# Seven attention tiles instead of eight before the expert stage of a fused attention and expert kernel

## What was changed

EARLY goes from 8 to 7, so that tile 7 (512 columns wide) is taken behind the pairs. The banks of the score tiles are numbered anew, and the two banks of the up product are exchanged. On TensorE a transpose of tile 4's probabilities and the value product of tile 3 now stand behind the transposes of the first two gathered rows and ahead of the load of the pair numbers. The scaling of batch 1's attention (finish_attention(1)) moves from pair step 3 to the place behind the maximum of tile 12.

```diff
-        up_bank = bank[0:2]
+        up_bank = [bank[1], bank[0]]
...
-        EARLY = 2 * TB
+        EARLY = 2 * TB - 1
...
+        def score_at(n):
+            return score_bank[n % 3 if n < EARLY else (n - EARLY + 2) % 3]
...
@@ VectorE
             def attend(n, first, end):
...
+                if n == NT - TB:
+                    finish_attention(1)
...
-            mask_zeros(EARLY - 1)
-            find_max(EARLY - 1)
             load_pairs(0)
             copy_up(0)
...
-                if n == 3:
-                    finish_attention(1)
@@ TensorE
                 if t == 0:
-                    pe.wait_ge(masked_ready, EARLY - 2)
+                    pe.wait_ge(masked_ready, EARLY - 1)
...
             for t in range(AHEAD):
                 transpose_row(t)
+            attend(DRAIN[-4], 0, EARLY)
             load_pairs(0)
...
-                if n in DRAIN:
+                if n in DRAIN and n >= 0:
                     attend(DRAIN[n], 0, EARLY)
```

More of the change, by code:

```diff
@@ L231, in rowsT_at @@
             return rowsT_bank[t % 2][:, t // 2 % TB * P:(t // 2 % TB + 1) * P]
-        assert EARLY % 3 == 2
+        assert EARLY % 3 == 1
+        def score_at(n):
+            return score_bank[n % 3 if n < EARLY else (n - EARLY + 2) % 3]
         CHUNK = 4
@@ L726, in mask_zeros @@
                     dve.wait_ge(masked_ready, n - 1)
-                v.tensor_scalar(pen[:, n % 2, 0:w], score_bank[n % 3][:, 0:w], 0.0, MASKED,
+                v.tensor_scalar(pen[:, n % 2, 0:w], score_at(n)[:, 0:w], 0.0, MASKED,
                                 ALU.is_equal, ALU.mult).then_inc(pen_ready, 1)
@@ L735, in find_max @@
                     dve.wait_ge(probT_psum, n - 3)
-                v.tensor_tensor_reduce(prob[:, n % 4, 0:w], score_bank[n % 3][:, 0:w], pen[:, n % 2, 0:w],
+                v.tensor_tensor_reduce(prob[:, n % 4, 0:w], score_at(n)[:, 0:w], pen[:, n % 2, 0:w],
                                        -SCALE, -SCALE * MAX_FLOOR, ALU.add, ALU.min, neg_max[:, n:n + 1]
@@ L981, in scores @@
                     pe.wait_ge(zT_ready[b], 1)
-                m.matmul(score_bank[n % 3][:, 0:w], zT[:, n * P:(n + 1) * P], xnT[:, b * S:b * S + w],
+                m.matmul(score_at(n)[:, 0:w], zT[:, n * P:(n + 1) * P], xnT[:, b * S:b * S + w],
                          start=True, stop=False)
-                m.matmul(score_bank[n % 3][:, w - P:w], ident_bf[:, :], causal[:, :], start=False, stop=True
+                m.matmul(score_at(n)[:, w - P:w], ident_bf[:, :], causal[:, :], start=False, stop=True
                          ).then_inc(score_psum, 1)
```

## The computation

```python
xn = layernorm(x)
q, k, v = xn @ WQ.T, xn @ WK.T, xn @ WV.T
scores = (q @ k.T) * 128 ** -0.5                      # per batch, 512 x 512
masked = where(tril(scores) == 0, -inf, scores)
s = softmax(masked) @ v
xr = rms_norm(xn, scale)
ids = argmin(dist2(xr, centroids))                    # one of 8 experts for each token
for e in range(8):
    a, g = split(xr @ up_w[e])
    y = (a * silu(g)) @ down_w[e]
    out = where(ids == e, y, out)
x = x + s * silu(out + xn)                            # the feed-forward's skip is xn
```

## The kernel as it stood

| | |
|---|---|
| median of 3 runs | 94.77 us (93.6 to 94.87) |
| time of the profiled execution | 93.39 us |
| span of the profiled execution | 91.6 us |
| TensorE busy | 76.8 us, 84% |
| VectorE busy | 69.9 us, 76% |
| ScalarE busy | 49.6 us, 54% |
| GpSimd busy | 52.0 us, 57% |
| chain that ended last, shares | TensorE 38%, VectorE 33%, DMA 11%, issue 8%, GpSimd 3% |
| largest lines of the chain | up product L1081 23%, down product L1100 10% |

### Its profile

How to read it: one execution, slowest core, us unless ns; L and a number is a source line. 1 busy time by engine, 2 the same in 40 slices (tenths; PEclk the granted TensorE clock), 3 DMA queues, 4 the chain that set the end, 5 groups by cost and what they waited for, 6 DMA issues and landing times.

```text
span 91.6 us, 2077 instructions
## 1 busy us (share of the span) xinstructions
PE 76.8 (84%) x596; PEld 66.8 (73%) x596; DVE 69.9 (76%) x254; ACT 49.6 (54%) x139; POOL 52.0 (57%) x79
## 2 busy tenths in 40 slices
PE   0797997887989956999999999999999879999300
PEld 0786985634566745999989999999999638698200
DVE  0499999899999997575777676687784699777960
ACT  0647795685538866862443446455345399666000
POOL 6990055699105877778771008778777871059800
PEclk9999999999999999999999999999999999999985
DMA  1882499989930333334333000111211110770355
GB/s 32 234 246 63 151 309 357 361 328 334 344 118 0 111 95 95 111 118 115 93 93 104 7 0 29 41 45 57 64 41 48 57 57 29 220 236 11 114 164 180
DMA packets 12058, 11.93 MB, mean 130 GB/s; under 512 B 1032, under 2 KB 9744, under 8 KB 12048
## 3 DMA queue, kind: packets, MB, share of 16 engines
q1 hardware_dynamic: 10464, 8.59, 29.0%
q0 software_dynamic: 1280, 3.15, 11.3%
q10 hardware_dynamic: 304, 0.07, 0.4%
HBM read 7.61 MB, written 4.19 MB: 129 GB/s over the span
## 4 chain that ended last, share of the span: by engine, by line
PE 38%; DVE 33%; DMA 11%; issue 8%; POOL 3%; ACT 1%; SPq 1%; DVEq 0%
PE banks L1081 23%; PE banks L1100 10%; DMA gate_tok<-gate_dram 5%; DVE rows_out L556 5%; DVE bn L532 4%; POOL gate_dram L352 3%; DMA x<-in_L_attn_x_dram 3%; DVE pen L727 3%; DMA gate_dram<-gate,token_of 2%; PE banks L1015 2%; PE banks L1054 2%; DVE moment L535 2%; DVE gate_tok L866 2%; DVE prob L736 1%; DVE gate_tok L760 1%
## 5 line engine op out<-in xcount | busy, mean ns | idle before, releaser
L1081 PE MATMUL banks<-rowsT,up_cur 128*128 x184 | 24.4, 276 | 0.6 <-issue 0.6
L1081 PEld LDWEIGHTS banks<-rowsT,up_cur 128*128 128x128 f32 x184 | 22.4, 192 | 0.8 <-issue 0.8
L352 POOL DMA_INDIRECT gate_dram<-gate,token_of x16 | 16.0, 998 | 11.4 <-ACT gate L495 10.8
L347 POOL DMA_INDIRECT rows<-rows_dram,token_of x16 | 15.5, 967 | 9.9 <-DMA rows_dram<-rows_out 5.3
L488 ACT ACTIVATE silu_g<-banks 128x256 f32<-128x256 f32 x23 | 8.8, 383 | 16.6 <-PE banks L1081 16.6
L835 DVE TENSOR_TENSOR hidT<-banks,silu_g 128x256 f32<-128x256 f32 x23 | 9.7, 422 | 6.9 <-ACT silu_g L488 6.9
L1100 PE MATMUL banks<-down,hidT 128*128 x92 | 14.1, 278 | 0.3 <-DVE rows L842 0.3
L816 DVE COPY up_cur<-up 128x512 f32 x23 | 10.0, 437 | 3.5 <-PE banks L1081 2.8
L1100 PEld LDWEIGHTS banks<-down,hidT 128*128 128x128 f32 x92 | 12.0, 192 | 0.8 <-issue 0.7
L1015 PE MATMUL banks<-values,probT 128*128 128x128 f32 x80 | 11.8, 279 | 0.0
L982 PE MATMUL banks<-xnT,zT 128*128 128x128 f32 (+3 forms) x32 | 11.6, 453 | 0.2 <-DVE neg_max L736 0.2
(11 more groups left out here) (137 smaller groups left out, 128.6 us busy)
## 6 DMA issues: line engine op xcount, KB each, us to landing
up<-in_L_ffn_up_w_dram SPq DMA_DIRECT2D x1, 2048.0 KB, 11.1
rows_dram<-rows_out SPq DMA_DIRECT2D x4, 512.0 KB, 4.4
x<-in_L_attn_x_dram SPq DMA_DIRECT2D x4, 256.0 KB, 4.2
gate_tok<-gate_dram SPq DMA_DIRECT2D x4, 256.0 KB, 4.1
out_dram<-gate_tok SPq DMA_DIRECT2D x3, 256.0 KB, 2.4
rows<-rows_dram,token_of POOLq DMA_INDIRECT x16, 2.8
gate_dram<-gate,token_of POOLq DMA_INDIRECT x16, 2.2
out_dram<-gate_tok SPq DMA_DIRECT2D x1, 192.0 KB, 2.6
```

The lines of the kernel that those rows point to most:

```text
L347: g.indirect_dma_start(rows[:, t, :], None, rows_dram, bass.IndirectOffsetOnAxis(token_of[:, t:t + 1], 0)).then_inc(gathered[t], 16)
L352: g.indirect_dma_start(gate_dram, bass.IndirectOffsetOnAxis(token_of[:, t:t + 1], 0), gate[:, t, :], None).then_inc(scattered, 16)
L1081: last = m.matmul(up_bank[t % 2][:, c * P:(c + 1) * P], up_cur[:, t % 3, c * P:(c + 1) * P], tile_at(rowsT, tiles[t]), start=True, stop=True)
```

## Timing with the edit

Faster: a run takes 0.75% less time than it did.

| | before | after |
|---|---|---|
| median of 20 runs | 93.87 us (93.02 to 95.48) | 93.17 us (92.3 to 95.61) |
| ratio to before, 95% interval | | 0.9925 [0.9899, 0.9951] |
| time of the profiled execution | 93.39 us | 92.71 us |
| span of the profiled execution | 91.6 us | 90.9 us |
| VectorE busy | 69.9 us | 68.6 us |

The forecast started from the 94.77 us of three runs; over twenty runs the same kernel took 93.87 us, so the forecast and its range started some 0.9 us too high. The ratios here compare undisturbed executions alone, while the medians hold disturbed ones as well. VectorE runs the same 254 instructions as before and is busy 1.3 us less: some of its instructions became shorter without being changed.

The account below looks back on a forecast made before the run. The prediction took attention, no longer the wait for the gates, to set the end: VectorE's last maximum 1.2 us later minus 0.9 us of waiting gives 0.3 us slower, 94.9 us, range 93.4 to 96.3.

Parts of the forecast that it names:

- The start: Start of the pairs: without tile 7's mask and maximum on VectorE, the first up product comes likelier 0.6 us sooner.
- The first pairs: TensorE among the first pairs: 0.9 us less work, so the pairs and the gates' scatter end about 1.5 us earlier.
- Tile 7's scores hold the last down products up by 0.6 us: End of the pairs: tile 7's scores (1.02 us) stand ahead of the last down products, delaying them some 0.6 us.
- VectorE's last maximum 1.2 us later: Last attention tiles: VectorE's last maximum comes some 1.2 us later than before, despite the earlier start.
- 0.94 us of waiting for the gates disappear: Kernel's end: VectorE's 0.94 us wait for the gates goes, since gates are now early and attention sets the end.
- So the sum is 1.2 minus 0.9, 0.3 us slower: Whole kernel: last maximum 1.2 us later, less 0.9 us of gate waiting, gives 0.3 us slower, counted as no change.
- 94.9 us, most likely within 2%: Whole kernel: 94.9 us; chance 0.73 within 2%, 0.1 faster by over 2%, 0.17 slower by over 2%.

## Looking back

### Why the prediction was wrong

The change made the kernel 0.75% faster, about 0.7 us, where 0.3 us slower was forecast. The main cause of the gain is at the end of the kernel: GpSimd's gate operations on batches 0 and 1 moved out from beside VectorE's gate operations on batch 2, and three of VectorE's operations became 1.57 us shorter in all. With most of GpSimd's gate work left out, the kernel before ran at 0.9776 of its time and the changed kernel at 0.9875 of the same time, so that without GpSimd's part the change costs 1.0%; with it, it brings 0.75%. With GpSimd's work in the changed kernel held back by one wait until it stood beside VectorE's again, the time was 1.0017 of the kernel before.

- *The start: 0.6 us won, since the load of the pair numbers comes out from under tile 7's maximum.* Right. The load took 1.10 us on VectorE's queue, and the first up product came 0.42 us earlier, though the operations on the pair numbers stood 0.16 us later (32.95 against 32.79) in this execution: 0.58 us. (Tile 7's mask took 0.90 us in the kernel before, not the 0.69 of the maximum; the 0.6 us does not hang on it.)
- *The first pairs: 0.9 us less; pairs and the gates' scatter end 1.5 us earlier.* Right for the pairs: from the first up product to the last it took 1.17 us less, and the last came 1.59 us earlier. Too much for the scatter: its last piece started only 0.86 us earlier (74.91 to 74.05), since GpSimd stood 1.03 us waiting for a gate behind the held-up down products.
- *Tile 7's scores hold the last down products up by 0.6 us.* Too small: 1.0 us. The last down product was 0.59 us earlier where the last up product was 1.59. The scores themselves took 0.63 us more, as forecast; the rest is a longer wait of the last down product for VectorE (0.66 against 0.30 us).
- *VectorE's last maximum 1.2 us later.* Too small: 1.85 us (81.23 to 83.08). The prediction's own terms (0.6 held up, 1.4 for mask and maximum, 0.9 for scaling, less 1.5) add to 1.4 already, and it names nothing that takes off the 0.2. The 1.85 are 0.60 us of earlier start, taken off, 1.33 for tile 7, 0.60 up to tile 12, most of it the wait for scores behind tile 7's transposes (0.51), 0.81 for batch 1's scaling, less 0.29 won back in a wait for scores before tile 14.
- *0.94 us of waiting for the gates disappear.* Right: no such wait is left, and the product on the gates began 0.95 us later than before, which is 1.85 less about 0.9.
- *So the sum is 1.2 minus 0.9, 0.3 us slower.* This step failed. It took what VectorE does behind the gates' arrival as of fixed length. With the sizes measured up to there, the sum was 0.95 us slower, and what came behind was about 1.5 us shorter: the product 1.30 to 1.01 us, the addition 1.51 to 0.56, the next addition 0.61 to 0.28 (together 1.57 us). VectorE's last addition ended 0.52 us earlier (88.55 to 88.03), and the profiled span is 0.7 us shorter.
- *94.9 us, most likely within 2%.* The change did stay within 2%, but partly by luck: the way up to the product on the gates was 0.65 us longer than forecast (0.95 against 0.3), and what lies behind it, which the prediction left alone, 1.5 us shorter. The stated time was also high by its start, 94.77 us, where twenty runs of the kernel before gave 93.87.

The size was readable before the change: a 384-wide product of VectorE that reads a bank of PSUM, the memory that TensorE writes its products to, took 0.56 us, and two operations of the same width with both inputs in the on-chip memory (SBUF) took 1.30 and 1.51 us beside GpSimd's. The rows show how: such a 384-wide operation of VectorE that began during one of GpSimd's ended 0.42 us behind that one's end, whenever it had begun. In the kernel before, GpSimd's ended at 83.74 and 85.28 and VectorE's at 84.16 and 85.70; in the changed kernel, at 84.40 and 84.82. That is a wait for the whole operation of the other engine, not a slower pace. The Trainium skill, page "SBUF — State Buffer", states this: a VectorE instruction with two SBUF inputs contends with a GpSimd instruction that reads SBUF (section "Who interferes with whom"), and the one that issues second "fully blocks" until the first is done (section "Summary: rules for kernel authors"). The traces agree, with 0.56 us alone against 1.51 us behind a GpSimd operation. They also agree with the first of these sections that one SBUF input does not contend: the scaling of batch 2's attention out of a bank took 0.56 us beside GpSimd's operations as well.

By the rows the gain comes of two shifts: gates that came earlier, so that GpSimd started at 79.19 instead of 81.12 us, and attention that came later. That the first was needed is shown by holding GpSimd back, which took the whole gain away; no run isolates the second. Of GpSimd's 1.93 us, 0.86 come from the earlier load of the gates (issued at 76.31 instead of 77.17); why that load also landed faster stays open.

### What to carry to other kernels

When a change moves a stretch by a microsecond, list what runs beside it on the other engines before and after, above all VectorE operations with two on-chip memory inputs beside GpSimd operations that read it: an operation that takes two or three times as long as one of the same width elsewhere in the trace may be a wait in disguise, as it was here, and then belongs in the sum. Here that term was worth 2.1 us in the kernel before (the time that it lost when most of GpSimd's gate work was left out), more than the 1.6 us won up to the last up product or the 1.85 us added to VectorE's last maximum. Where two engines' work collides this way, moving the one that is off the critical path is worth trying by itself; no run here tried it without the rest of the change.

### What the runs showed of the hardware

- VectorE's operations with two on-chip memory inputs ended 0.41 to 0.42 us (384 wide) behind the end of the GpSimd operation that they met, in all five cases seen. GpSimd lost by it too: its 512-wide operations that began during one of VectorE's took 1.46 to 1.59 us instead of 1.27, in four cases.
- Leaving out most of the work of GpSimd's four operations made the kernel before 2.1 us faster although GpSimd is not on the chain of waits at that place: the chain shows the lost time only as long VectorE operations and as 1.37 us of "issue" (start us, us, what):

```profile
82.86 1.31 DVE gate_tok L760
...
84.19 0.06 DVE gate_tok L761
84.25 1.37 issue
```

- A load of twelve pair numbers into registers took 1.10 us the first time and some 0.86 us in the median, on VectorE's queue, before and after the change alike.
